# Twelve item buffers, a bias product on TensorE and another order of work in a graph layer with a mixture of experts

### Which function is being tuned?

```python
x = x + gnn(layernorm(x), item_feat, adj)      # x 10000 x 128, adj 10000 x 10000
x = x + ffn(layernorm(x))
# gnn
h = item_feat @ W_item.T + b_item              # 10000 x 128
b = user_feat @ W_user.T + b_user              # user_feat is layernorm(x)
return relu(adj @ h + b)
# ffn, D_MODEL 128, 8 experts of 256, TOP_K 2
gate_logits = x_flat @ Wg + bg + bias
topk_vals, topk_idx = top_k(gate_logits, 2)
combine = (one_hot(topk_idx, 8) * softmax(topk_vals)[..., None]).sum(axis=1)
hid = relu(einsum('td,edh->teh', x_flat, W1) + b1)
y = einsum('teh,ehd->ted', hid, W2) + b2
return einsum('ted,te->td', y, combine)
```

### What was edited?

- The item features get twelve buffers of 128x512 instead of four. They lie over `hid_sb`, `hid_hi` and `hid_lo`, which the feed-forward part uses once h is made.
- The bias of h is no longer added by VectorE. Each bank of h begins with a product of a 32-row matrix of ones (only the first rows count) with the high and low rows of the bias, and the item products are summed onto it. ScalarE reads the bank as soon as TensorE is done.
- The ones and the bias rows are made at the start by VectorE and ScalarE; the loads at the start are `bias_rows` and W_item instead of one wider load.
- The order of all engines' lists is another one. The loop begins at slot -24, and every load, split and product has an entry of its own in a table, where the splits of adj had been issued at fixed distances (4 chunks ahead for the high part, 3 for the low one, loads 6).

```diff
-ITEMS = 4
+ITEMS = 12
@@
-H_MADE = [-18, -14, -10, -6, -2, 1, 8, 12, 13, 18, 20, 24, 28, 31, 37, 43, 43, 44, 50, 60]
+PRE = 24
+LOAD_ITEM = [-24, -23, -23, -21, -11, -8, -8, -8, -8, -4, 5, 10, 11, 11, 15, 22, 32, 34, 48, 58]
+LOAD_ADJ = [-20, -13, -13, -11, -9, -8, 4, 5, 11, 14, 15, 17, 25, 49, 51, 53, 54, 54, 54, 57, 57, 70, 73, 73,
...
+H_MADE = [-24, -18, -15, -15, -15, -7, -7, -7, 12, 12, 22, 26, 28, 32, 33, 35, 53, 55, 55, 65]
+H_HIGH = [-22, -1, 1, 1, 3, 3, 3, 5, 6, 16, 18, 20, 20, 30, 32, 37, 55, 56, 57, 67]
+H_LOW = [-23, -14, -13, -3, 5, 5, 5, 18, 19, 33, 33, 34, 35, 36, 37, 37, 54, 65, 65, 66]
+HI_AT = [-23, -8, -5, 2, 2, 5, 5, 5, 7, 8, 23, 28, 44, 47, 48, 48, 48, 55, 57, 58, 65, 69, 69, 75, 75, 76, 88,
...
+LO_AT = [-15, -15, -2, 12, 12, 12, 13, 13, 32, 33, 34, 34, 38, 38, 38, 46, 51, 54, 62, 64, 66, 71, 71, 80, 82,
...
+        with nc.sbuf_tensor("items", [P, ITEMS, BANK], F32) as items:
+            pass
         hid_sb = sb("hid_sb", [P, HR, BANK])
         hid_hi = sb("hid_hi", [P, HR, BANK], F32R)
         hid_lo = sb("hid_lo", [P, HR, BANK], F32R)
@@ SyncE
-                sp.dma_start(hid_sb[:, g % ITEMS, 0:n], itemT[:, 4 * g * P:4 * g * P + n])\
+                sp.dma_start(items[:, g % ITEMS, 0:n], itemT[:, 4 * g * P:4 * g * P + n])\
                   .then_inc(item_loaded[g % ITEMS], 16)
@@
+            sp.dma_start(x1T[0:CR, 0, P:P + R_END], bias_rows).then_inc(bias_loaded, 16)
+            sp.dma_start(wiT, start).then_inc(start_loaded, 16)
+            for s in range(-PRE, SLOTS):
+                for g in range(GROUPS):
+                    if s == LOAD_ITEM[g]:
+                        load_items(g)
...
+                for c in range(CH):
+                    if s == LOAD_ADJ[c]:
+                        load_adj(c)
@@ TensorE
             def make_h(g):
+                n = min(4, TILES - 4 * g)
+                if g == 0:
+                    pe.wait_ge(bias_made, 3)
+                if g >= len(h_sums):
+                    pe.wait_ge(h_lo_made, g - len(h_sums) + 1)
+                pe.matmul(h_sums[g % len(h_sums)][:, 0:n * D], ones,
+                          bias_both.unsqueeze(1).broadcast_to([CR, n, D]), start=True, stop=False)
...
-                                   hid_sb[:, g % ITEMS, t * P:(t + 1) * P], wiT, start=True, stop=True)
+                                   items[:, g % ITEMS, t * P:(t + 1) * P], wiT, start=False, stop=(t == n - 1))
@@ ScalarE
             def h_hi_part(g):
-                act.wait_ge(h_full, g + 1)
+                act.wait_ge(h_made, g + 1)
@@ VectorE
-            def h_with_bias(g):
-                n = min(4, TILES - 4 * g)
-                dve.wait_ge(h_made, g + 1)
-                h = h_sums[g % len(h_sums)][:, 0:n * D].rearrange("p (t d) -> p t d", d=D)
-                dve.tensor_tensor(h, h, b_item.broadcast_to([P, n, D]), ALU.add).then_inc(h_full, 1)
+            def bias_low_part():
+                dve.wait_ge(bias_made, 2)
+                dve.scalar_tensor_tensor(out=bias_both, in0=bias_both, scalar=bias_sign, in1=bias_low,
+                                         op0=ALU.mult, op1=ALU.add).then_inc(bias_made, 1)
```

More of the change, by code:

```diff
@@ L82 @@
[L82 to L130, removed]
@@ new lines @@
+ADJ_AT = list(range(ADJ_SLOTS))
+ONE, TWO, TAIL_SLOT = TILES, 2 * TILES, 3 * TILES
+SMALLS = 7
+SMALLS_LOW = 25
+X_STATS_FIRST = -24
+LOAD_X = [None, 90, 149]
+LOAD_XT = [53, 153, 180]
+X_BIAS = [54, 148, 221]
+X_STATS = [None, 103, 138]
+X_ROOT = [None, 104, 151]
+X_SHIFT = [31, 119, 144]
+X_NORM = [11, 117, 152]
+TURN_X = [38, 124, 156]
+XLN_LO = [55, 130, 159]
+USER = [68, 149, 165]
+X1 = [72, 161, 234]
+TURN_X1 = [80, 174, 240]
+X1_SHIFT = [81, 175, 253]
+X1_NORM = [77, 181, 260]
+TURN_LN = [85, 183, 257]
@@ new lines @@
+LN_LO = [88, 180, 262]
+GATE = [86, 194, 261]
+ROUTE_TOP = [88, 194, 268]
+ROUTE_EXP = [88, 195, 264]
+TURN_C = [102, 208, 274]
+SPREAD = [107, 211, 279]
+RESULT = [209, 310, 429]
+STORE = [222, 305, 365]
+X1_ROOT = [72, 161, 236]
+X1_MEAN = [76, 168, 251]
+LN_HI = [86, 191, 261]
+ROUTE_SHARE = [92, 199, 268]
+COMB = [98, 208, 290]
+XLN_HI = [48, 130, 154]
+W_LOAD = [11, 13, 63, 88, 89, 98, 113, 125]
+W_SPLIT = [17, 21, 66, 88, 91, 100, 121, 131]
+W_LOW = [12, 25, 54, 88, 88, 91, 119, 119]
+LAYER1 = [
[3 rows of a table added]
+]
@@ L134 @@
+RELU = [
[3 rows of a table added]
+]
+WEIGH = [
[3 rows of a table added]
+]
+SPLIT_HI = [
[3 rows of a table added]
+]
+SPLIT_LO = [
[3 rows of a table added]
+]
+LAYER2 = [
[3 rows of a table added]
+]
 HIGH_BY_VECTOR = [(3, 8, 9, 10, 12, 13), (1, 2, 15), (1, 2, 5, 6, 8, 9, 10)]
@@ L138, with build @@
 C_ID, C_WU, C_WG, C_B1, C_BU, C_IOTA, C_SIGN, C_BG, C_BIAS, C_END = 0, 128, 256, 264, 280, 281, 313, 314, 346, 378
-S_WI, S_BI, S_B2, S_B2_LOW, S_END = 0, 128, 256, 384, 512
-def build(nc, adjT, itemT, x, xT, w1, w2, consts, selector, start, outT):
+R_BI, R_BI_LOW, R_SIGN, R_END = 0, 128, 256, 257
+S_B2, S_B2_LOW, S_END = 0, 128, 256
+def build(nc, adjT, itemT, x, xT, w1, w2, consts, selector, start, bias_rows, b2_rows, outT):
     with ExitStack() as ctx:
@@ L212, in build @@
         iota = cst[:, C_IOTA:C_IOTA + Q * E].rearrange("p (q e) -> p q e", q=Q)
[L214 to L217, removed]
+        wiT = x1T[:, 0, 0:D]
+        bias_raw = x1T[0:CR, 0, P + R_BI:P + R_BI + D]
+        bias_low = x1T[0:CR, 0, P + R_BI_LOW:P + R_BI_LOW + D]
+        bias_sign = x1T[0:CR, 0, P + R_SIGN:P + R_SIGN + 1]
+        b2_raw = pre[0:CR, 1, S_B2:S_B2 + D]
+        b2_low = pre[0:CR, 1, S_B2_LOW:S_B2_LOW + D]
+        ones_raw = pre[0:CR, 0, 0:P]
+        bias_both = combT[:, 0:D]
+        ones = combT[:, D:D + P]
         b2_sign = cst[0:CR, C_SIGN:C_SIGN + 1]
@@ L232, in build @@
         start_loaded = sem("start_loaded")
+        bias_loaded = sem("bias_loaded")
+        bias_made = sem("bias_made")
+        ones_filled = sem("ones_filled")
         b2_loaded = sem("b2_loaded")
@@ L242, in build @@
         h_made = sem("h_made")
-        h_full = sem("h_full")
         h_hi_made = sem("h_hi_made")
@@ L392, in load_xT, with load_w @@
                 sp.dma_start(xT_sb[:, 0:WIDTHS[b]], xT[b]).then_inc(xT_loaded, 16)
+            def load_w(i):
+                if i == 0:
+                    sp.wait_ge(select_made, 1)
+                if i == 3:
+                    sp.wait_ge(x1_ready, 1)
+                if i >= 2:
+                    sp.wait_ge(w_lo_made, i - 1)
+                sp.dma_start(w_raw[i], (w1, w2)[i % 2][:, quarter(i // 2)]).then_inc(w_loaded[i], 16)
             def store(b):
@@ L397, in store @@
                     sp.dma_start(outT[b][:, part], x1T[:, b % 2, part]).then_inc(out_stored, 16)
[L399 to L402, removed]
-                    load_x(0)
[L404 to L426, removed]
+            sp.dma_start(x1T[0:CR, 0, P:P + R_END], bias_rows).then_inc(bias_loaded, 16)
[4 more added lines that the diff above has]
+                        load_items(g)
+                if s == LOAD_X_FIRST:
+                    load_x(0)
+                for c in range(CH):
+                    if s == LOAD_ADJ[c]:
+                        load_adj(c)
+                if s == LOAD_SMALLS:
+                    sp.dma_start(cst[:, :], consts).then_inc(const_loaded, 16)
+                    sp.dma_start(select_raw, selector).then_inc(select_loaded, 16)
+                    sp.dma_start(pre[0:CR, 1, 0:S_END], b2_rows).then_inc(b2_loaded, 16)
+                for i in range(W_PIECES):
+                    if s == W_LOAD[i]:
+                        load_w(i)
                 for b in range(BLOCKS):
@@ L581, in _ @@
                         user(b)
-                if s < ADJ_SLOTS:
-                    adj_tile(s // TILES, s % TILES)
+                for i in range(ADJ_SLOTS):
+                    if s == ADJ_AT[i]:
+                        adj_tile(i // TILES, i % TILES)
         @block.scalar
@@ L621, in relu_hidden @@
                     act.wait_ge(hid_ready, freed(relus, b, k))
+                if b == 0 and k == 0:
+                    act.wait_ge(small_made, SMALL)
                 act.activation(place(relus, b, k), place(sums, b, k), ACT.Relu,
@@ L630, in split_hidden, with bias_parts, w_hi_part @@
                 copy(place(highs, b, k), place(weighted, b, k)).then_inc(hid_hi_made, 1)
+            def bias_parts():
+                act.wait_ge(ones_filled, 1)
+                copy(ones, ones_raw).then_inc(bias_made, 1)
+                act.wait_ge(bias_loaded, 16)
+                copy(bias_both, bias_raw).then_inc(bias_made, 1)
+            def w_hi_part(i):
+                act.wait_ge(w_loaded[i], 16)
+                copy((w1_hi, w2_hi)[i % 2][:, quarter(i // 2)], w_raw[i]).then_inc(w_hi_made, 1)
             def small_parts():
@@ L638, in small_parts @@
                 copy(wu_hi[:, :], wuT).then_inc(small_made, 1)
-            for c in range(AHEAD_HI):
-                for g in H_BEFORE_HI[c]:
-                    h_hi_part(g)
-                hi(c)
-            for s in range(SLOTS):
```

(57 more changed lines are left out.)

33 lines of the change are left out of this document (10 added, 23 removed), and 30 rows, old and new, of tables (HI_AT, LAYER1, LAYER2, LOAD_ADJ).

### Where does the old version spend its time?

One profiled execution on the slowest core, in us unless ns is written; L12 is line 12 of the kernel. 1 busy time (PEld: TensorE's weight loads), 2 busy tenths in 40 slices (PEclk: granted clock), 3 DMA queues, 4 the chain that ended last, 5 costly groups with the idle time before them and its releaser, 6 DMA issues.

```text
span 262.1 us, 3798 instructions; the slowest of 8 cores (249.2 to 262.1 us)
## 1 busy us (share of the span) xinstructions
PE 233.9 (89%) x1226; PEld 199.2 (76%) x1226; DVE 212.8 (81%) x387; ACT 170.0 (65%) x245; POOL 64.1 (24%) x50
## 2 busy tenths in 40 slices
PE   2687984999639986999999999999999999999995
PEld 2687984999528864888888867888878788886883
DVE  0678993988838889497999869999995995798994
ACT  1355854476547657496959477896766776948661
POOL 0100030010211301163260005430003027835641
PEclk9959998899967997799999999999999999999999
DMA  6999998978998999968997899999999900001001
GB/s 146 281 329 309 308 239 282 278 269 219 283 303 263 295 318 228 349 210 278 303 314 213 276 287 336 303 319 328 304 323 278 349 10 0 1 0 42 0 0 39
DMA packets 20304, 60.37 MB, mean 230 GB/s; under 512 B 2311, under 2 KB 4036, under 8 KB 20286
## 3 DMA queue, kind: packets, MB, share of 16 engines
q1 hardware_dynamic: 20286, 60.14, 74.4%
HBM read 59.49 MB, written 0.64 MB: 229 GB/s over the span
## 4 chain that ended last, share of the span: by engine, by line
PE 65%; DMA 23%; DVE 5%; issue 3%; ACT 2%; SPq 0%; DVEq 0%; ACTq 0%
PE acc L439 15%; PE acc L440 14%; PE acc L441 14%; DMA hid_sb<-itemT_dram 13%; DMA raw<-adjT_dram 11%; DVE adj_lo L756 4%; PE hid L452 4%; PE hid L439 3%; PE hid L441 3%; PE hid L440 3%; PE y L439 2%; PE y L441 2%; PE y L440 2%; ACT adj_hi L588 1%; PE turn_b L458 1%
## 5 line engine op out<-in xcount | busy, mean ns | idle before, releaser
L588 ACT ACTIVATE adj_hi<-raw 128x1000 fp32r<-128x1000 f32 (+1 forms) x109 | 107.1, 993 | 40.4 <-DMA raw<-adjT_dram 36.6
L756 DVE TENSOR_TENSOR adj_lo<-raw,adj_hi 128x1000 fp32r<-128x1000 f32 x97 | 117.7, 1234 | 13.1 <-ACT adj_hi L588 12.1
L439 PE MATMUL acc<-adj_hi,h_hi 128*128 128x500 f32 (+1 forms) x234 | 88.5, 378 | 0.8 <-DVE adj_lo L756 0.7
L440 PE MATMUL acc<-adj_lo,h_hi 128*128 128x500 f32 (+1 forms) x234 | 85.3, 365 | 0.0
L441 PE MATMUL acc<-adj_hi,h_lo 128*128 128x500 f32 (+1 forms) x234 | 85.0, 363 | 0.0
L439 PEld LDWEIGHTS acc<-adj_hi,h_hi 128*128 128x128 f32 x234 | 46.8, 200 | 7.2 <-issue 2.2
L441 PEld LDWEIGHTS acc<-adj_hi,h_lo 128*128 128x128 f32 x234 | 46.5, 199 | 6.3
L440 PEld LDWEIGHTS acc<-adj_lo,h_hi 128*128 128x128 f32 x234 | 46.8, 200 | 4.6
L702 POOL TENSOR_TENSOR hid_lo<-hid_sb,hid_hi 128x500 fp32r<-128x500 f32 (+1 forms) x22 | 31.3, 1430 | 74.0 <-ACT hid_hi L588 66.4
L452 PE MATMUL hid<-x1T,hid_sb 128*128 128x128 f32 x80 | 14.9, 345 | 12.3 <-DMA hid_sb<-itemT_dram 12.2
L622 ACT ACTIVATE pre<-hid,cst 128x250 f32<-128x250 f32 (+1 forms) x32 | 18.2, 568 | 11.0 <-PE hid L441 6.9
(11 more groups left out here) (122 smaller groups left out, 302.8 us busy)
## 6 DMA issues: line engine op xcount, KB each, us to landing
raw<-adjT_dram SPq DMA_DIRECT2D x97, 500.0 KB, 7.6
hid_sb<-itemT_dram SPq DMA_DIRECT2D x19, 256.0 KB, 8.2
x1T<-w_dram SPq DMA_DIRECT2D x4, 256.0 KB, 8.4
xT_sb<-w_dram SPq DMA_DIRECT2D x4, 256.0 KB, 8.9
raw<-adjT_dram SPq DMA_DIRECT2D x2, 250.0 KB, 4.2
xT_sb<-xT_dram SPq DMA_DIRECT2D x2, 250.0 KB, 7.3
x_rows<-x_dram SPq DMA_DIRECT2D x2, 224.0 KB
raw<-adjT_dram SPq DMA_DIRECT2D x1, 375.0 KB, 4.9
```

The lines of the kernel that those rows point to most:

```text
L439: pe.matmul(out, hi, m_hi, start=start, stop=False)
L440: pe.matmul(out, hi, m_lo, start=False, stop=False)
L588: return act.activation(out, in_, ACT.Copy)
L756: last = dve.tensor_tensor(adj_lo[:, c % LO_RING, 0:n], raw[:, c % RING, 0:n], adj_hi[:, c % HI_RING, 0:n], ALU.subtract)
```

### What were the times without the change?

| | |
|---|---|
| time, three runs | 263.96 us median (262.1, 263.96, 276.55) |
| profiled execution | 264.07 us, span of its slowest core 262.1 us |
| spans of the eight cores | 249.2 to 262.1 us |
| granted TensorE clock, by core | 0.947 to 0.978 |
| TensorE products, busy | 233.9 us (89%) |
| VectorE, busy | 212.8 us (81%) |
| ScalarE, busy | 170.0 us (65%) |
| DMA | 60.37 MB, HBM read 59.49 MB, 229 GB/s over the span |
| chain that ended last | PE 65%, DMA 23%, DVE 5%, issue 3%, ACT 2% |

### What did the forecast say?

Before 104 us TensorE was taken to starve for loads, afterwards to be saturated. About 7 us from item waits and 3 from the transposes' wait, less some 2 for products and joints, gave 8 us off 264: 256 us, range 248 to 265.

### Did it help?

New time over old: 1.0314, so slower.

| | before | changed |
|---|---|---|
| median | 263.47 us (10 runs) | 271.77 us (10 runs, 269.68 to 273.55) |
| ratio | 1 | 1.0314, 95% interval 1.0263 to 1.0366 |
| spans of the cores | 249.2 to 262.1 us | 260.1 to 271.8 us |
| TensorE busy | 233.9 us | 248.5 us |
| VectorE busy | 212.8 us | 209.3 us |

A forecast was written before the change was run, and what follows sets the result against it.

The forecast's parts named there:

- Before 104 us TensorE starves: Start of the kernel: TensorE busy only 6.36 of 13 us at first and 19.02 of 26 in 52 to 78.
- the item waits of 13.8 us: TensorE's waits for item features before 104 us; about half, 7 us, was counted as saved by twelve buffers.
- the wait of 6.2 us ahead of the first layer norm's transposes: One TensorE wait before 104 us, itself behind a load of adj; about 3 us of it was counted as saved.
- Twenty products cost some 5 us: Bias products added to TensorE, priced like 500-column ones, in a stretch where it idles.
- the joints: Places where the new order fits less well; together with the added products they were to cost some 2 us.
- There the order of work can hardly win anything: From about 104 us on: TensorE is saturated, 27.00 of 27 us busy in 104 to 131, so order hardly helps.
- The strongest way to the other side: Saturated stretch or tail: late loads or splits, or strung-out block 2 pieces, take back 8 us and more; 268 us.
- block 2's pieces strung out in the tail: Block 2's feed-forward pieces, last at slot 429 instead of 405, left spread in the tail; part of the 268 us case.
- 0.14 for slower: Whole kernel: the chance given to a slower result, beside 0.58 for faster by over 2% and 0.28 for within 2%.
- Items fetched earlier put adj later: Loads before block 0's end: bytes stay the same, so only about half of the 13.8 us was counted.
- bytes bound block 0: Block 0: most item waits are the price of bytes that must arrive before it ends; DMA 0.98 in 26 to 39.

### Why was the prediction wrong?

The prediction was 256 us, 248 to 265, with 0.58 for faster; measured were 271.77 us, 3.1% (2.6 to 3.7%) slower than the 263.47 us of before.

**The main cause is that block 0 became longer.** It ends at 75.8 us instead of 67.4 in the mean of the eight cores, 8.4 us later, and everything behind it takes 189.5 instead of 190.7 us. Kernels with the parts put in one after the other divide the loss: with the twelve buffers alone, in the old order, the time was 1.011 of before (1.006 to 1.017); with the bias product as well 1.020 (1.011 to 1.028); with the new order as well 1.031 (1.026 to 1.037). Block 0 ended at 68.2, 72.2 and 75.8 us, and the mean span of the profiled execution was 259.2, 262.5 and 265.3 us, against 258.1 before. So the two parts that were meant to help make the kernel 2.0% slower, which is shown, and the new order adds about 1.1%; how the 2.0% divide between buffers and product, and the size of the order's part, are likely only, as neighbouring intervals overlap.

**What makes block 0 longer.** First, the bias product costs more than its own time. A bank of h between two tiles takes 1.34 us with it and 0.80 without at the full rate, 2.45 and 1.57 at half the rate, and 2.73 and 1.71 where banks follow each other. With 8 banks ahead of tile 0 and 12 behind, that is an estimate of 8 x 1.02 + 12 x 0.54 = 14.6 us of TensorE's time; in the old order its busy time in block 0 grew by 13.0 us, of which 9.0 went into idle time, and the block ended 4.0 us later. Second, the rate: without the product the banks alone brought the full rate at 7.5 to 13.0 us, with it no core of seven kernels had it before 22.9 us (in an eighth, dense products ran first). Third, the new order makes eight banks of h ahead of tile 0 instead of five, so that tile 0 starts at 27.8 us instead of 15.8 and the full rate comes at 30.4 us in the mean.

**The new order moves time from block 1 to the rest.** From the end of block 1's adj stage the kernel before needs 104.1 us in the mean of the cores and the changed kernel 110.7, and the figure is 103.6 to 105.1 us on every core of three kernels with the old order there and 110.6 us or more on every core of those with the new one. Between the slowest cores it is 7.3 us (103.6 and 111.0). Of these, 3.3 are TensorE work that used to lie in block 1's stage (472 products instead of 462, 103.6 instead of 100.3 us busy); 4.1 are idle time in a stretch that had been all but full (3.3 us before, 7.4 now): about 2 us waiting for low parts of adj in block 2's stage, and 2.0 us in the tail, for the weights of the router and for parts of the hidden layer. Against that block 1's stage became 7.8 us shorter, from 86.6 to 78.8: it has 3.2 us less TensorE work and 4.5 us less idle time, with the wait ahead of the layer norm's transposes at 0.7 instead of 5.1 us in the mean. The two nearly cancel, and whether the shorter stage can be had without the longer rest was not tried.

**What the prediction said, step by step.**

- Before 104 us TensorE starves, and the item waits of 13.8 us and the wait of 6.2 us ahead of the first layer norm's transposes shrink. They did, to 2.7 and 0.7 us. The waits shrank as forecast, but the first saving never reached the end of block 0; the second is a part of what block 1's stage won.
- Twenty products cost some 5 us, in a stretch in which TensorE idles, and with the joints only some 2 us of the sum. This was the failing step. The price was about a third of the 14.6 us above, and the idle time that was to hide the products is the same that the buffers were to save: in the old order with both, TensorE idled 5.3 us in block 0 instead of 13.2, was busy 66.9 instead of 54.2, and the block ended 4.8 us later, not earlier.
- "There the order of work can hardly win anything", from 104 us on. Here a second step failed: that an order cannot win where TensorE is full was taken as if it could not lose either. The rest became 6.6 us longer, through work moved in and operands that come late. It did not decide the sign, as block 1's stage gave 7.8 us back.
- The strongest way to the other side was a load or split placed too late in the saturated stretch, or block 2's pieces strung out in the tail, to 268 us. Such waits came, 4.1 us of added idle time, but they were not the main part; the loss in block 0, which was, stands in none of the ways. The measured time was 4 us beyond, and 0.14 for slower was far too low.
- Items fetched earlier put adj later, and bytes bound block 0. For the kernel before this fits: in block 0 TensorE waited 11.4 us for items in the mean, with a DMA share of 0.91. In the changed kernel the bound has passed to TensorE. With every bias product issued twice, which adds 6.2 us of TensorE's time by the rows, block 0 ended 4.9 us later. With three banks moved behind tile 0 the full rate came at 22.9 to 24.8 us on four cores and at 32.7 to 33.6 us on three, and block 0 ended at 72 and at 76.5 us. But ahead of tile 0 the rate is not all: with 16 dense products put first, block 0 had 9 us less at half the rate (21.4 instead of 30.4) and ended no earlier, at 77.1 us. The Trainium skill has the rule ("TensorE: Matmul & The Clock Gate", Part 1: The HAM clock gate): the half rate is the default, and activity releases it. The trace agrees in that the rate is low at the start of every kernel here. The Trainium skill gives on the same page a start-to-start of 426.7 ns cold and 215.7 ns warm for 512 columns. The 16 dense products agree with the first figure (0.43 us each at first), and the second product of a pair adds 0.43 and 0.23 us; but the single bias product ahead of item products took 0.72 and 0.43 us, and there the measurement decides.

**Does a later end of block 0 matter?** Within one order, yes. With the old order block 0 ended at 67.4, 68.2 and 72.2 us and block 1 at 154.0, 155.2 and 158.6; with the new one the earliest of each were 74.0 and 151.8 us, the latest 80.7 and 162.5. So block 1's end is no fixed point that loads set. That the changed kernel's block 1 ended only 0.6 us late comes from its shorter stage. One thing that helps there is that 20.0 MB instead of 18.5 have arrived when block 0 ends, while it is 43.2 MB against 43.6 at the end of block 1; how much each cause gives was not isolated. Filling the hole in the loads alone moved nothing: with ScalarE's small copies moved (DMA share 1.00 instead of 0.51 in 26 to 39 us) block 0 ended at 75.5 us and the kernel took 271.61.

**What stays open.** The twelve buffers with the old order and the addition cost 1.1% (0.6 to 1.7%), and nothing in the profiles says where. The new start before the old rest was not run, and the run the other way round had a joint that cost time of its own (block 0 at 75.1 us instead of 72.2), so that the order's share ahead of and behind block 0 is not divided by experiment. Why the bias product keeps the banks from bringing the full rate was not tried, nor which of the moved pieces behind block 1 cost how much.

### What carries over to other kernels?

Idle time can be spent once. A change that both removes an engine's waits and hands it new work must count the work in full wherever the waits are gone; here 13.0 us more busy time met 9.0 us of idle time, and block 0 ended 4.0 us later. An added product is priced by what it does to the whole group around it, from the group's start to the next one's, at the rate that the engine has at that place: 0.54 and up to 1.02 us here, where a 500-column product would have said 0.25. Where the bounding engine is full a new order can still lose, by operands that come late and by work moved in. And a loss that seems to vanish at the next mark may be covered by a gain of another part; kernels that differ in one part alone tell them apart.

### What was not expected of the hardware?

- The clock column read 1.00 for the changed kernel's first 39 us, while the item products' groups of eight took 2.08 us up to 28 us and 1.16 us later, and 250-column products followed each other at 0.21 and then 0.12 us: half the rate (1.2 GHz), then the full one (2.4 GHz). The record begins with the first change of the clock, at 32.0 us on core 3, so the rate ahead of it is to be read from durations.
- Banks of h with the bias product, made one after the other from 5.5 to 27.7 us with waits of not over 1.4 us, did not bring the full rate; it came 1.1 to 4.3 us after the first adj tile. Banks without it did, in three kernels, at 7.5 to 13.0 us on every core. In the kernel before the rate fell again at 13.2 us on core 4, in a wait for items that began at 11.2. When 16 dense products ran ahead of them, four banks ran at the full rate, and it fell back after waits of 0.58 and 1.88 us.
- In one execution of one program the rate rose at 23 to 25 us on some cores and at 33 us on others, although all had started tile 0 within 1.1 us. It moved the end of block 0 by some 4.5 us, which is more than most edits did.
